# Row attention's output projection with the weights held and the gated rows streamed, and two stages written without loops

## The diff under test

In the row stage the gated rows of a whole group are kept (`og` gets the dimension R and two buffers). `out_turned` then holds Wo's two halves as the stationary side and streams 512 columns of gated rows, positions j = 0 and 1 into partitions 0 to 63 and 64 to 127 of one PSUM tile. ScalarE copies that tile to `ot`, and four transposes in `out_rows` turn it back to rows in `ps_h`, which now has one buffer. `out_turned(g - 1)` stands after attend(0) of group g, `out_rows(g - 1)` after the second project of group g, and ScalarE's copy stands after both sigmoids of its step. The loops of both stages become straight code.

```diff
-        og = sb("og", [P, 2, 2, 2, P])
+        og = sb("og", [P, 2, 2, 2, R, P])
+        ot = sb("ot3", [P, R * P])
-        ps_h = [kit.ps(c, f"ps_h3{b}", [P, 2 * R, D]) for b in range(2)]
+        ps_t = kit.ps(c, "ps_t3", [P, R * P])
+        ps_h = kit.ps(c, "ps_h3", [P, 2 * R, D])
...
         def groups(eng, step):
-            for g in range(-1, 1):
+            for g in range(-1, GROUPS):
                 step(g, g % 2)
-            with eng.Fori(0, (GROUPS - 2) // 2) as n:
-                for b in range(2):
-                    step(n * 2 + 1 + b, (1 + b) % 2)
-            step(GROUPS - 1, (GROUPS - 1) % 2)
...
         def _(act):
+            def turned(g):
+                hold(act, ot_done, g + 1)
+                hold(act, h_done, g)
+                act.activation(ot[:], ps_t[:], ACT.Copy).then_inc(ot_out, 1)
             def step(g, b):
                 if there(g, 1):
...
                         for j in range(2):
                             done = act.activation(sig[:, x, half, j], ps_p[half][j][:].rearrange("p (i t) -> p i t", i=R), ACT.Sigmoid, bias=bg[:, half:half + 1])
                         done.then_inc(proj_out, 1)
+                if there(g, -1):
+                    turned(g - 1)
             groups(act, step)
+            turned(GROUPS - 1)
...
             def residual(g, b):
-                hold(dve, h_done, g * R + R)
-                dve.tensor_tensor(res[:, b], ps_h[b][:], bo[:].unsqueeze(1).to_broadcast([P, 2 * R, D]), ALU.add)
+                hold(dve, h_done, g + 1)
+                dve.tensor_tensor(res[:, b], ps_h[:], bo[:].unsqueeze(1).to_broadcast([P, 2 * R, D]), ALU.add)
...
-                        hold(dve, h_done, g * R + i - 1)
-                        dve.tensor_tensor(og[:, i % 2], ps_o[i % 2][:], sig[:, b, :, :, i, :], ALU.mult).then_inc(og_out, 1)
-                        if i == 1 and there(g, -1):
+                        if i == 0:
+                            hold(dve, ot_done, g - 1)
+                        dve.tensor_tensor(og[:, b, :, :, i, :], ps_o[i % 2][:], sig[:, b, :, :, i, :], ALU.mult).then_inc(og_out, 1)
+                        if i == 3 and there(g, -1):
                             residual(g - 1, (b + 1) % 2)
...
-            def out_rows(g, b, i):
-                hold(pe, og_out, g * R + i + 1)
-                if i == 0:
-                    hold(pe, h_out, g - 1)
-                for j in range(2):
-                    for half in range(2):
-                        mm = pe.matmul(ps_h[b][:, 2 * i + j, :], og[:, i % 2, half, j, :], wo[:, half, :], start=(half == 0), stop=(half == 1), **skip)
+            def out_turned(g, b):
+                hold(pe, og_out, g * R + R)
+                hold(pe, ot_out, g)
+                for half in range(2):
+                    for j in range(2):
+                        mm = pe.matmul(ps_t[64 * j:64 * j + 64], wo[:, half, :], og[:, b, half, j].rearrange("p i t -> p (i t)"), start=(half == 0), stop=(half == 1),
+                                       tile_position=(0, 64 * j), **skip)
+                mm.then_inc(ot_done, 1)
+            def out_rows(g):
+                hold(pe, ot_out, g + 1)
+                hold(pe, h_out, g)
+                for i in range(R):
+                    mm = pe.transpose(ps_h[:, 2 * i:2 * i + 2, :].rearrange("p j d -> p (j d)"), ot[:, P * i:P * i + P], wts.ident[:])
                 mm.then_inc(h_done, 1)
...
                     if there(g, 1) and i in (1, 2):
                         project(g + 1, (b + 1) % 2, i - 1)
-                    if there(g, 0) and i > 0:
-                        out_rows(g, b, i - 1)
                     if i == 0 and there(g, -1):
-                        out_rows(g - 1, (b + 1) % 2, R - 1)
+                        out_turned(g - 1, (b + 1) % 2)
+                    if i == 2 and there(g, -1):
+                        out_rows(g - 1)
             groups(pe, step)
-            out_rows(GROUPS - 1, (GROUPS - 1) % 2, R - 1)
+            out_turned(GROUPS - 1, (GROUPS - 1) % 2)
+            out_rows(GROUPS - 1)
...
-            first = 1
-            loops = (SEQ - AHEAD - first) // ROUND
-            for b in range(-AHEAD, first):
-                step(b, b % ROUND, at)
-            with eng.Fori(0, loops) as i:
-                for r in range(ROUND):
-                    step(i * ROUND + first + r, (first + r) % ROUND, at)
-            for b in range(first + loops * ROUND, SEQ + BEHIND):
+            for b in range(-AHEAD, SEQ + BEHIND):
                 step(b, b % ROUND, at)
```

More of the change, by code:

```diff
@@ L569, in row_attention_out @@
         v_in = sem("v_in3")
+        ot_done, ot_out = sem("ot_done3"), sem("ot_out3")
         block = kit.block(c)
```

## What the kernel has to compute

```python
q, k, v = heads(mn @ Wq), heads(mn @ Wk), heads(mn @ Wv)   # (64, 256, 8, 32)
g = sigmoid(mn @ Wg + bg)                                   # (64, 256, 8, 32)
att = softmax(einsum('slhc,tlhc->sth', q, k) * scale, axis=1)   # over the sequences
o = einsum('sth,tlhc->slhc', att, v) * g
h = h + o.reshape(64, 256, 256) @ Wo + bo                   # Wo: 256 x 64
# then, per sequence, causal attention with 4 heads of 16, then the rest
```

## The kernel as it stood

| what | value |
|---|---|
| time, median of 3 | 3362.6 us (3355.08 to 3363.53) |
| profiled execution, its time / its span | 3359.64 us / 3357.7 us |
| row attention's output stage, 564 to 728 us of the span | PE busy 162.68 of 164 us, DVE 63.90, ACT 39.48, granted clock 1.00 |
| causal attention, in 900 to 1000 us | PE busy 88.98 of 100 us, DVE 85.96, ACT 62.17, POOL 37.91, granted clock 1.00 |
| row stage: `og` multiply on DVE | 64 times, 0.69 us each |

### One profiled run, no edit

One profiled execution on the slowest core, in us unless ns is written; L12 is line 12 of the kernel. 1 busy time (PEld: TensorE's weight loads), 2 busy tenths in 40 slices (PEclk: granted clock), 3 DMA queues, 4 the chain that ended last, 5 costly groups with the idle time before them and its releaser, 6 DMA issues. The chain is left out here.

```text
span 3357.7 us, 62925 instructions
## 1 busy us (share of the span) xinstructions
PE 2329.8 (69%) x17860; PEld 1480.9 (44%) x17868; DVE 1936.5 (58%) x4611; ACT 1179.4 (35%) x2349; POOL 1438.2 (43%) x1574
## 2 busy tenths in 40 slices
PE   2656658978888869999999954545333331799990
PEld 1434335756666653333333322212123220788880
DVE  2222233438888867777777658888878883011115
ACT  0222212216666643334344346666611110122220
POOL 6777772013333323333333210000007777577771
PEclk9778778989999989999999976766555555555555
DMA  3122122421000004344433512122200000445545
GB/s 70 50 62 59 53 62 86 125 80 30 13 0 0 0 11 96 85 85 85 85 85 85 192 50 88 66 110 75 90 26 25 26 25 26 109 127 129 132 109 150
DMA packets 231184, 240.11 MB, mean 72 GB/s; under 512 B 128411, under 2 KB 171705, under 8 KB 221823
## 3 DMA queue, kind: packets, MB, share of 16 engines
q1 hardware_dynamic: 156031, 180.51, 19.8%
q0 software_dynamic: 30720, 29.62, 3.6%
q10 hardware_dynamic: 44288, 28.32, 3.0%
HBM read 176.46 MB, written 64.03 MB: 72 GB/s over the span
## 5 line engine op out<-in xcount | busy, mean ns | idle before, releaser
L283 POOL DMA_INDIRECT gath<-in_emb,rows_now x384 | 395.1, 1029 | 128.6 <-issue 128.6
L2351 POOL DMA_INDIRECT ys_dram<-y,to x320 | 314.6, 983 | 129.0 <-issue 93.2
L1308 ACT ACTIVATE gate<-ps_g 128x512 f32<-128x512 f32 (+2 forms) x352 | 210.0, 597 | 352.8 <-PE ps_u L1370 277.3
L2021 POOL DMA_INDIRECT xs_dram<-rows,slot_now x256 | 263.5, 1029 | 113.8 <-issue 113.5
L1369 PE MATMUL ps_g<-flt,dense_up 64*128 64x512 f32 x512 | 268.8, 625 | 26.6 <-DVE hid L1244 26.6
L1370 PE MATMUL ps_u<-xw,dense_up 64*128 64x512 f32 x512 | 269.8, 628 | 0.0
L1151 POOL TENSOR_TENSOR hid<-up,wide_r 126x512 f32<-126x512 f32 (+1 forms) x96 | 125.4, 1309 | 250.7 <-DVE up L1244 244.8
L2334 DVE COPY y<-ps_y 128x256 f32<-128x256 f32 x80 | 34.0, 425 | 337.3 <-PE ps_y L2382 337.3
L1244 DVE TENSOR_TENSOR hid<-ps_u,gate 128x512 f32<-128x512 f32 x256 | 171.7, 687 | 98.1 <-ACT gate L1308 71.9
L376 DVE COPY qk<-ps_qk 128x512 f32<-128x512 f32 (+1 forms) x68 | 44.8, 660 | 242.7 <-PE ps_qk L451 242.7
L1567 POOL TENSOR_TENSOR rs<-var,half 128x16 f32<-128x16 f32 x8 | 25.0, 3129 | 360.0 <-DVE var L1722 360.0
(11 more groups left out here) (379 smaller groups left out, 6344.6 us busy)
## 6 DMA issues: line engine op xcount, KB each, us to landing
wide_x<-wexp SPq DMA_DIRECT2D x64, 512.0 KB, 7.4
wide_r<-wexp SPq DMA_DIRECT2D x256, 84.0 KB
row_values<-v_now SPq DMA_DIRECT2D x16, 1024.0 KB, 4.0
v<-row_values SPq DMA_DIRECT2D x16, 1024.0 KB, 4.8
Bb<-bc_dram SPq DMA_DIRECT2D x16, 1024.0 KB, 4.7
Cb<-bc_dram SPq DMA_DIRECT2D x16, 1024.0 KB, 5.5
w<-in_moe_w ACTq DMA_DIRECT2D x160, 96.0 KB
w<-in_moe_w SPq DMA_DIRECT2D x160, 96.0 KB
```

The lines of the kernel that those rows point to most:

```text
L283: pool.indirect_dma_start(gath[:, b, n, t, :], None, a[f"emb{n + 2}"], bass.IndirectOffsetOnAxis(ap=rows_now[:, b, n, t:t + 1], axis=0), b ...
L1308: act.activation(gate[r, j % 4], ps_g[r, j % 3], ACT.Silu).then_inc(s["gated"], 1)
L2021: pool.indirect_dma_start(xs, bass.IndirectOffsetOnAxis(ap=slot_now[:, q, j, t:t + 1], axis=0), rows[:, q, j, t, :], None).then_inc(s["sca ...
L2351: pool.indirect_dma_start(ys.rearrange("p t d -> (p t) d"), bass.IndirectOffsetOnAxis(ap=to[:, b, t:t + 1], axis=0), y[:, b, t, :], None, ...
```

## Measured

Run time stayed within half a per cent, up by 0.3%.

The changed kernel takes 3368.97 us (median of 20 runs, 3365.3 to 3372.2) against 3357.43 us for the kernel before (20 runs, 3354.73 to 3365.37): ratio 1.003, 95% interval 1.0023 to 1.0037, so 11.5 us slower. The profiled execution took 3367.74 us with a span of 3365.2 us.

What follows compares the result with a forecast made beforehand. The prediction took TensorE's queue to bound the row stage. Some 15 us more there, less 5 us given back by the causal stage, was summed to +9 to +10 us: 3372 us, range 3354 to 3392.

Steps and rivals of the forecast that it cites:

- The queue bounds the row stage.: Row stage before the change: TensorE's queue is busy 162.68 of 164 us, and a group takes 10.3 us with no gap.
- The new projection saves 1.0 us of queue a group.: Row stage: four `out_rows` of 4.1 us replaced by `out_turned` at 2.1 us and four transposes at 1.0 us.
- A wait of 2.15 us appears.: Row stage: TensorE idles before the transposes for ScalarE's copy behind the sigmoid; net +1.2 us in each of 14 groups.
- the row stage's +15: Whole row stage: +16.5 us over 14 groups, first group sheds 3, last 1, longer tail adds 2; some 15 us longer.
- The causal stage gives back 5 us without its loop.: Causal stage: looped steps take 7.40 us each, a full straight step 7.31; over 57 steps that gives back 5 us.
- The forecast's other side: Strongest way to a faster result: quicker straight causal steps, while the row stage's wait is partly hidden; 3357 us.
- part of the wait stays hidden: Row stage, half of the faster case: TensorE's wait before the transposes is partly hidden; no separate size given.
- straight causal steps settle at 7.21 us or lower: Causal stage, half of the faster case: straight steps match undisturbed looped ones or beat them, giving 11 to 15 us.

## Afterwards

### Why the prediction was right

It said 9 to 10 us slower, 3372 us from a time before of 3362.6, and 11.5 us slower was measured, 3368.97 against 3357.43. It gave a slowdown of more than 0.3% a chance of 0.45 only; the measured interval, 0.23 to 0.37%, lies on both sides of that limit. The mechanism in the row stage was right. The closeness of the sum is partly luck, as shown below. The main cause of the outcome is a wait that the change put into the row stage: TensorE's transposes need a copy that ScalarE makes only after the sigmoid of the project directly ahead of them. It idles 2.19 us (2.04 in the first) in each of 14 groups, and after six of these waits TensorE's clock is also down to 1.2 GHz for the two `attend` blocks that follow and part of the wide product, which costs 1.25 us each time. With the copy put ahead of the sigmoids and nothing else changed, the row stage went from 180.8 to 155.0 us and the kernel from a ratio of 1.003 to one of 0.995.

Point by point:

- "The queue bounds the row stage." Right: TensorE was never idle there before, and with only the stage's loop written out the stage kept its length (163.7 against 164.1 us).
- "The new projection saves 1.0 us of queue a group." Too small. The wide product was put at 2.1 us and takes 1.87; the transposes were put at 1.0 us and take 0.56, because a row of eight instructions was read as four transposes of two instructions, as a float32 matmul has, where it was eight transposes of one each: the causal stage makes 12 transposes for each of 64 sequences, and its trace has 768 such instructions. Removed 4.1, added 2.4: 1.7 us saved a group.
- "A wait of 2.15 us appears." Right, in cause and size: 2.19 us.
- Left out: a loss of some 0.25 us a group to the gate's multiply ahead of the wide product (two `attend` blocks take 2.02 us from start to start, with that wait 2.25), and the clock. Idle time ahead of the half-clock stretches is what causes them: with two throwaway matmuls in the wait the granted clock was 1.00 all through the stage, the row stage 7.0 us shorter, and the ratio to before 1.0007 in place of 1.003. Six stretches of 1.25 us make 7.5.
- So the row stage's +15, measured +16.7, was close by luck: its errors cancel, about 10 us too much for the two products against some 3.5 and 7.5 us left out. A group at full clock takes 11.08 us where 11.5 was forecast, and 12.33 with the slow stretch.
- "The causal stage gives back 5 us without its loop." The forecast priced every straight step at 7.31 us, from one near the end of the stage; in the changed kernel most take 7.23 to 7.29, and the stage gives back 7.0, of which 1.4 us are lost again in the unchanged dense stage. Alone on the kernel before, straight causal code gave 5.9 us in its stage, lost 3.4 in the dense stage, and made no difference that the runs can show (1.000, interval 0.9991 to 1.001). With the loop put back into the changed kernel, the kernel was 22.6 us slower than before, where the changed kernel is 11.5 slower: by the medians straight causal code is worth some 11 us there (the intervals allow 4 to 19), 8.7 of them in its own stage and 2.8 in the dense stage by the traces. That the longer steps once per pass (7.67 and 7.49 against 7.21) go away with the loop is shown in both pairs of traces; what makes them longer is not shown. What the whole kernel gains was nothing in one pair and some 11 us in the other, and why it differs is known only in part: the dense stage with the loop put back lost 3.7 us in its first 83, where the granted clock of its second 40 us was 0.85 in place of 0.96.
- The forecast's other side had two halves. That part of the wait stays hidden did not come: 15 waits, 31.6 us. That straight causal steps settle at 7.21 us or lower, for 11 to 15 us, did not come either in the trace of the changed kernel, where nearly all steps take 7.23 us or more and the stage gives 7.0; only the timed pair with the new projection, at some 11 us, comes near it.

Open: why the dense stage, with unchanged code, takes 705.9 to 710.5 us in the seven traces, one of each kernel. It was longest with only the causal code written out (709.7) and with only the row stage changed (710.5). For the second, 3.7 us were lost near its start, together with the lower clock; the first had no such second fall of the clock there, and 2.3 of its 3.4 us were lost behind the first add into H. Where the code lies in memory may matter; no run tests it. For the loops, the "Instruction fetch mechanics" section of the page "Runtime: NRT & Kernel Launch" in the Trainium skill says that a taken branch to code outside the fetched window stalls. The causal stage agrees in direction (its slow steps, 7.67 and 7.49 us, stand once per pass), the row stage does not (163.7 us without its loop, 164.1 with it), and no run here isolates a fetch.

### What to carry to other kernels

Before an intermediate copy is put on another engine, look at what stands ahead of it in that engine's order: a 0.6 us copy behind a sigmoid that depends on the matmul just issued cost 2.2 us a group, and moving it up by one place turned a loss of 11 us into a gain of 17. The smaller TensorE work did save its 1.7 us a group, but the wait that came with it took 2.2, and a wait can cost more than its length, since matmuls after it can run at half clock. When the work before a residual is moved to the end of a group, check what stands behind that residual on the DMA queue: here the next load did, and with the copy moved up it became the next limit, 13.1 us in 12 groups. And where two semaphores end a wait, see which of the two was really last: the profile put five of these waits down to an engine that had long been done.

### What the runs showed of the hardware that was not expected

- After an idle time of 2.19 us the granted clock fell to 0.50 in six of the groups and stayed at 1.00 in the others, with the same work ahead of it. With the wait filled by 1.98 us of matmuls whose product nobody reads, the clock stayed at 1.00 and the program ran some 8 us faster.
- A float32 transpose of 128x128 is one instruction of 0.14 us in the queue (four in 0.56), a float32 matmul with the same stationary size and 64 columns two (eight instructions, for four matmuls, in 1.03).
- Two matmuls that fill different halves of the output partitions ran side by side: eight instructions of 512 columns took 1.87 us, where the filler's four, which stand one behind the other, lasted 1.98 us.
- A stage with the same code can get another course of the clock: in the trace in which it fell to 0.50 once more for some 5 us near the start of the dense stage, 3.7 us were lost by there, and the stage took 710.5 us in place of 706.3.
